# Feed-forward two before feed-forward one inside each block of a three-part transformer layer

## The chip, the cores and the metric

The kernel runs on all 8 cores of one Trainium2 chip. Each core takes 4 of the 32 sequences and works alone; the cores exchange nothing. The time is the device time of the slowest core, in microseconds (us), as a median over several runs. The trace shown was taken from one execution, on its slowest core.

## The reference

A sequence has 2048 rows of 1024 numbers (float32). The layer has three parts, each with a residual and a layer norm in front: a feed-forward product with a sign matrix, causal attention whose queries and keys are one 64-wide projection, and the same feed-forward product again.

```python
def _L0_ffn_ref(x, weight):
    return jnp.einsum('bsi,oi->bso', x, jnp.sign(weight))

def _L0_attn_ref(hidden_states, W_basis, W_v, b_v, W_o, b_o):
    latent = hidden_states @ W_basis.T
    v = hidden_states @ W_v.T + b_v          # 16 heads of 64
    scores = jnp.einsum('bqr,bkr->bqk', latent, latent) / sqrt(64)
    att = softmax(where(causal, scores, -inf))
    y = einsum('bqk,bhkd->bhqd', att, v)
    return y.reshape(B, T, C) @ W_o.T + b_o

x = x + 0.5 * _L0_ffn_ref(_layernorm(x), weight)      # feed-forward one
x = x + _L0_attn_ref(_layernorm(x), ...)              # attention
x = x + 0.5 * _L0_ffn_ref(_layernorm(x), weight)      # feed-forward two
```

## The kernel before, in words

Rows are worked in tiles of 128 and in blocks of two tiles; a core has 32 blocks (n = 0 to 31), 8 to a sequence, so block n holds tiles t = 2n and t + 1. Float32 operands are split into a high and a low bfloat16 part, and the attention attends over the normalised rows themselves, whose value and output matrices are multiplied into one beforehand (mh, ml). x_sb holds 8 tiles of x, which the three parts update in place.

Each engine's program is written out by hand, and semaphores tie them together. In block n TensorE runs: `attend(n)` (scores and attended rows over the i + 1 pairs of tiles of the sequence so far, i = n % 8), then for blocks 1 to 30 `ffn("f1", ...)` for tiles t + 2 and t + 3 (feed-forward one, one block ahead) and `ffn("f2", ...)` for tiles t - 2 and t - 1 (feed-forward two, one block behind), then `row_sums(n)`, `behind` (the product of the attended rows with mh and ml, two tiles, each in two halves), with `latents(n + 1)` between the second and the third half, and the norms and first scores of block n + 1 between the third and the fourth. A call of `ffn` is two groups, one for each half of the 1024 columns, of 16 matmuls each (L279).

All groups of `ffn` and `behind` share two PSUM banks, gb0 and gb1, in turn. `group_order()` numbers them, and `group_room(k)` (L242) makes group k wait until VectorE's `add_group` (L503), which adds a group's result to x_sb, is through with group k - 2.

VectorE, beside these additions, makes for each layer norm the statistics (`statistics`, L454 to L461; norm 1, 2 and 3 belong to the three parts) and the low parts. GpSimd raises the variance to the power -1/2 (`invert`, L834) and adds the output bias to x_sb (`add_bias`, L867, 128 x 1024). For norm 2, VectorE writes the normalised rows to n32 (`normalised`, L480), ScalarE makes their high part (`high_keys`, L711), and VectorE the low part (`low_keys`, L487), both in hst.

SP's queue carries all loads, stores and DMA transposes (`transpose(k, t)`, L928) in program order: a step whose semaphores are not there holds all steps behind it. Transposed tiles land in t1, t2 and t3, which `ffn("f1")`, `latents` and `ffn("f2")` read; each holds two tiles, so a transpose also waits for the last reader of its half. `latents(n + 1)` waits for the transposes of tiles t + 2 and t + 3 of norm 2:

```python
            def latents(n):
                bank = small_room(("lat", n))
                for r in range(2):
                    pe.wait_ge(d_t[2][r], 16 * (n + 1))
```

Of the kernel before, what the change touches and what calls it, by code (L numbers as in the profile page):

```python
# [21 lines left out]
LAST = NBLK - 1  # L22
# [11 lines left out]
def group_order():  # L34

    out = [("f1", t, h) for t in range(4) for h in range(2)]
    for n in range(NBLK):
        if 1 <= n < LAST:
            out += [("f1", 2 * n + 2 + t, h) for t in range(2) for h in range(2)]
        if 1 <= n < LAST:  # L40
            out += [("f2", 2 * n - 2 + t, h) for t in range(2) for h in range(2)]
        out += [("m", 2 * n + t, h) for t in range(2) for h in range(2)]
    out += [("f2", 2 * LAST - 2 + t, h) for t in range(4) for h in range(2)]
    return out
# [20 lines left out]
def build_program():  # L65
# [12 lines left out]
    with ExitStack() as _st:  # L78
# [150 lines left out]
        def _(pe):  # L229
# [40 lines left out]
            def ffn(which, t):  # L270
                k3 = 1 if which == "f1" else 3
                buf = t1 if which == "f1" else t3
                pe.wait_ge(d_t[k3][t % 2], 16 * (t // 2 + 1))
                for h in range(2):
                    k = GROUP[(which, t, h)]
                    group_room(k)
                    for low in range(2):
                        for c in range(NCH):
                            done = pe.matmul(gb[k % 2][:, :], chunk(buf, t, c, low),  # L279
                                             sgn[:, c * C + h * 512:c * C + (h + 1) * 512],  # L280
                                             start=(low == 0 and c == 0),
                                             stop=(low == 1 and c == NCH - 1))
                    done.then_inc(p_group, 1)
# [132 lines left out]
            for n in range(NBLK):  # L416
                attend(n)
                if 1 <= n < LAST:
                    for t in range(2):
                        ffn("f1", 2 * n + 2 + t)  # L420
                    for t in range(2):
                        ffn("f2", 2 * n - 2 + t)
                    row_sums(n)
                behind(2 * n, 0)
                if n == 0 or n == LAST:
                    row_sums(n)
                behind(2 * n, 1)
                if n < LAST:
                    latents(n + 1)
                behind(2 * n + 1, 0)  # L430
                if n < LAST:
                    norms(n + 1)
                    scores(n + 1, 0)
                behind(2 * n + 1, 1)
# [4 lines left out]
        def _(ve):  # L439
# [43 lines left out]
            def low_keys(t):  # L483
                o = (t % 16) * 2 * C
                ve.wait_ge(v_n32, t + 1)
                ve.wait_ge(a_hi[2], t + 1)
                ve.tensor_sub(hst[:, o + C:o + 2 * C], n32[:, :],  # L487
                              hst[:, o:o + C]).then_inc(v_lo[2], 1)

            def add_group(which, t, h):  # L490
                k, s = GROUP[(which, t, h)], t % 8
                ve.wait_ge(p_group, k + 1)
                if which == "f1":
                    ve.wait_ge(g_pw[1], t + 1)
                    scale = rs[1][:, s:s + 1]
                elif which == "f2":
                    ve.wait_ge(g_pw[3], t + 1)
                    scale = rs[3][:, s:s + 1]
                else:
                    ve.wait_ge(v_rz, t // 2 + 1)  # L500
                    ve.wait_ge(g_bd, t + 1)
                    scale = rz[:, t % 2:t % 2 + 1]
                ve.scalar_tensor_tensor(xt(t, h), gb[k % 2][:, :], scale, xt(t, h),  # L503
                                        ALU.mult, ALU.add).then_inc(v_group, 1)
# [126 lines left out]
            for n in range(NBLK):  # L631
                i, t = n % BPB, 2 * n
                if n:
                    add_group("m", t - 1, 1)
                    statistics(3, t - 1)
                if i >= 1:
                    low_exponentials(n, 1)
                if n:
                    low_centred(3, t - 1)
                for j in range(2, i + 1):  # L640
                    low_exponentials(n, j)
                low_attended(n)
                if 1 <= n < LAST:
                    add_group("f1", t + 2, 0)
                    add_group("f1", t + 2, 1)
                    statistics(2, t + 2)
                    add_group("f1", t + 3, 0)
                    normalised(t + 2)
                    low_keys(t + 2)
                    add_group("f1", t + 3, 1)  # L650
                    statistics(2, t + 3)
                    add_group("f2", t - 2, 0)
                    normalised(t + 3)
                    low_keys(t + 3)
                    add_group("f2", t - 2, 1)
                    if n + 2 <= LAST:
                        statistics(1, t + 4)
                    add_group("f2", t - 1, 0)
                    if n + 2 <= LAST:
                        low_centred(1, t + 4)  # L660
                    add_group("f2", t - 1, 1)
                    if n + 2 <= LAST:
                        first_norm(t + 5)
                if n == 0:
                    first_norm(4)
                    first_norm(5)
                reciprocals(n)
                add_group("m", t, 0)
                add_group("m", t, 1)
                statistics(3, t)  # L670
                if n < LAST:
                    join_latents(n + 1)
                low_centred(3, t)
                if n < LAST:
                    low_latents(n + 1)
                add_group("m", t + 1, 0)
                if n < LAST:
                    score_bias(n + 1)
                    low_exponentials(n + 1, 0)
            t = 2 * LAST + 1  # L680
# [8 lines left out]
        def _(ac):  # L689
# [112 lines left out]
            for n in range(NBLK):  # L802
                i, t = n % BPB, 2 * n
                if i >= 1:
                    exponentials(n, 1)
                if n:
                    high_centred(3, t - 1)
                for j in range(2, i + 1):
                    exponentials(n, j)
                high_attended(n)  # L810
                if 1 <= n < LAST:
                    high_keys(t + 2)
                    high_keys(t + 3)
                if n + 2 <= LAST:
                    high_centred(1, t + 4)
                    high_centred(1, t + 5)
                if n < LAST:
                    move_latents(n + 1)
                high_centred(3, t)
                if n < LAST:  # L820
                    high_latents(n + 1)
                    exponentials(n + 1, 0)
# [3 lines left out]
        def _(po):  # L826
# [53 lines left out]
            for n in range(NBLK):  # L880
                i, t = n % BPB, 2 * n
                if i >= 1:
                    accumulate(n, 1)
                if n:
                    invert(3, t - 1)
                for j in range(2, i + 1):
                    accumulate(n, j)
                if 1 <= n < LAST:
                    invert(2, t + 2)
                    invert(2, t + 3)  # L890
                if n < LAST:
                    add_bias(t + 2)
                    add_bias(t + 3)
                if n + 2 <= LAST:
                    invert(1, t + 4)
                    invert(1, t + 5)
                invert(3, t)
                if n < LAST:
                    accumulate(n + 1, 0)
# [3 lines left out]
        def _(sy):  # L903
# [63 lines left out]
            for n in range(NBLK):  # L967
                t = 2 * n
                if n:
                    transpose(3, t - 1)  # L970
                if 1 <= n and n + 2 <= LAST:
                    load(t + 4)
                    load(t + 5)
                if 1 <= n < LAST:
                    transpose(2, t + 2)
                    transpose(2, t + 3)
                    store(t - 2)
                if n + 2 <= LAST:
                    transpose(1, t + 4)
                if 1 <= n < LAST:  # L980
                    store(t - 1)
                if n + 2 <= LAST:
                    transpose(1, t + 5)
                transpose(3, t)
            transpose(3, 2 * LAST + 1)
            for t in range(2 * LAST - 2, 2 * LAST + 2):
# [29 lines left out]
```

## Time and profile before

| | us |
|---|---|
| median of three runs | 2635.15 |
| lowest run | 2634.77 |
| the profiled execution | 2629.46 |
| its span, slowest core (all cores 2625.0 to 2627.9) | 2627.9 |
| TensorE busy | 2566.3 (98%) |
| VectorE busy | 1292.8 (49%) |
| ScalarE busy | 543.5 (21%) |
| GpSimd busy | 434.1 (17%) |

In the profile PE is TensorE's matmuls, PEld its weight loads, DVE VectorE, ACT ScalarE, POOL GpSimd and SP the queue that issues the DMAs. L279 is line 279 of the kernel. An arrow in a row reads "writes <- reads", and brackets at its end give the idle time of the engine before it and what ended it. A line of a timeline can merge several instructions (x64); its length runs from the first start to the last end.

### The profile page before, as it was taken

What the parts mean: (1) busy time and instruction counts of PE and PEld (TensorE: products, weight loads), DVE (VectorE), ACT (ScalarE), POOL (GpSimd) and SP (SyncE); (2) the same over time, 40 slices, a digit from 0 to 9 for tenths busy, and PEclk for the clock granted to TensorE, in tenths of its full rate; (3) what the DMA queues carried; (4) which work ended last, traced back from release to release, by engine and by line L of the source; (5) the groups of instructions that cost most, each with busy time, mean ns of one, the idle gap of its engine ahead of it and who ended that gap; (6) DMA issues with size and microseconds to landing.
All of it is one profiled execution on the core that took longest, in us unless ns stands there. A gap on an engine that the chain in (4) does not pass through costs nothing.

```text
span 2627.9 us, 43379 instructions; the slowest of 8 cores (2625.0 to 2627.9 us)
## 1 busy us (share of the span) xinstructions
PE 2566.3 (98%) x15828; PEld 1505.2 (57%) x15828; DVE 1292.8 (49%) x2079; ACT 543.5 (21%) x779; POOL 434.1 (17%) x437
## 2 busy tenths in 40 slices
PE   7989999999999999999999999999999999999999
PEld 3455555665645556556655555666564555655664
DVE  6455554435365544454355555444536554455332
ACT  4222221122111222211221221122112122221110
POOL 0111111211111111212111111111121111111210
PEclk9999999999999999999999999999999999999999
DMA  7333322133143322322225332323214432332011
GB/s 222 73 65 81 81 64 67 40 73 66 34 110 82 78 51 65 81 57 42 64 57 105 81 81 57 73 41 73 57 33 105 90 70 59 73 81 57 17 41 49
DMA packets 422783, 183.57 MB, mean 70 GB/s; under 512 B 402993, under 2 KB 403121, under 8 KB 422578
## 3 DMA queue, kind: packets, MB, share of 16 engines
q1 hardware_dynamic: 421248, 180.39, 30.3%
q8 instruction: 134, 2.20, 0.3%
q14 instruction: 71, 0.58, 0.1%
q10 hardware_dynamic: 1330, 0.40, 0.1%
HBM read 46.54 MB, written 33.55 MB: 30 GB/s over the span
## 4 chain that ended last, share of the span: by engine, by line
PE 96%; DVE 2%; issue 1%; DMA 0%; ACT 0%; ACTq 0%; DVEq 0%; POOL 0%; POOLq 0%
PE gb L279 33%; PE zb L360 9%; PE zb L363 9%; PE zb L365 9%; PE gb L294 9%; PE gb L295 8%; PE gb L296 8%; PE ub L332 2%; PE ub L307 2%; PE ub L331 2%; DVE x_sb L503 1%; PE zb L236 1%; PE zb L238 1%; PE zb L237 1%; DVE n L480 1%
## 5 line engine op out<-in xcount | busy, mean ns | idle before, releaser
L279 PE MATMUL gb<-sgn,t 128*128 128x512 bf16 x4096 | 895.9, 379 | 28.6 <-DVE x_sb L503 28.6
L279 PEld LDWEIGHTS gb<-sgn,t 128*128 128x128 bf16 x4096 | 397.7, 98 | 512.9 <-issue 44.8
L360 PE MATMUL zb<-ph,hst 128*128 128x256 bf16 (+1 forms) x2304 | 603.9, 267 | 0.0
L363 PE MATMUL zb<-pl,hst 128*128 128x256 bf16 (+1 forms) x2304 | 602.8, 267 | 0.0
L365 PE MATMUL zb<-ph,hst 128*128 128x256 bf16 (+1 forms) x2304 | 601.1, 267 | 0.0
L294 PE MATMUL gb<-mh,zh 128*128 128x512 bf16 x1024 | 389.2, 380 | 9.1 <-DVE zl L509 9.1
L295 PE MATMUL gb<-ml,zh 128*128 128x512 bf16 x1024 | 388.8, 380 | 0.0
L296 PE MATMUL gb<-mh,zl 128*128 128x512 bf16 x1024 | 388.8, 380 | 0.0
L834 POOL TENSOR_TENSOR rs<-ve,mhalf 128x1 f32<-128x1 f32 x192 | 115.2, 600 | 1406.3 <-DVE ve L461 1406.3
L552 DVE TENSOR_TENSOR pl<-e_sb,ph 128x512 bf16<-128x512 f32 (+1 forms) x144 | 124.1, 862 | 333.9 <-ACT ph L760 333.9
L503 DVE SCALAR_TENSOR_TENSOR x_sb<-gb,rs,x_sb 128x512 f32<-128x512 f32 x256 | 191.2, 748 | 148.1 <-PE gb L279 147.9
L454 DVE BATCH_NORM_STATS2 bst<-x_sb 128x6 f32<-128x512 f32 x384 | 246.2, 682 | 13.9 <-DVE x_sb L503 0.9
L360 PEld LDWEIGHTS zb<-ph,hst 128*128 128x128 bf16 x2304 | 225.2, 98 | 34.6
L365 PEld LDWEIGHTS zb<-ph,hst 128*128 128x128 bf16 x2304 | 225.4, 98 | 23.2
L363 PEld LDWEIGHTS zb<-pl,hst 128*128 128x128 bf16 x2304 | 225.5, 98 | 22.7
L703 ACT ACTIVATE st<-x_sb,nm 128x1024 bf16<-128x1024 f32 x128 | 146.9, 1148 | 367.6 <-DVE nm L459 367.6
L468 DVE SCALAR_TENSOR_TENSOR st<-x_sb,mv,st 128x1024 bf16<-128x1024 f32 x128 | 164.4, 1284 | 115.8 <-ACT st L703 115.8
L503 DVE SCALAR_TENSOR_TENSOR x_sb<-gb,rz,x_sb 128x512 f32<-128x512 f32 x128 | 96.1, 751 | 248.6 <-PE gb L296 246.3
L750 ACT ACTIVATE e_sb<-ub,cb 128x512 f32<-128x512 f32 (+1 forms) x144 | 95.6, 664 | 562.9 <-PE ub L332 453.6
L711 ACT ACTIVATE hst<-n 128x1024 bf16<-128x1024 f32 x64 | 67.6, 1057 | 564.8 <-DVE n L480 564.8
L509 DVE TENSOR_TENSOR zl<-zb,zh 128x512 bf16<-128x512 f32 x128 | 79.5, 683 | 193.3 <-ACT zh L719 193.3
L294 PEld LDWEIGHTS gb<-mh,zh 128*128 128x128 bf16 x1024 | 102.9, 100 | 123.3 <-issue 10.2
(106 smaller groups left out, 1794.4 us busy)
## 6 DMA issues: line engine op xcount, KB each, us to landing
x_sb<-x_in SPq DMA_DIRECT2D x64, 512.0 KB, 4.7
y_out<-x_sb SPq DMA_DIRECT2D x64, 512.0 KB, 3.5
x_sb<-wo_t SPq DMA_DIRECT2D x8, 512.0 KB, 7.5
x_sb<-wv_n SPq DMA_DIRECT2D x8, 512.0 KB, 8.0
x_sb<-w_t SPq DMA_DIRECT2D x8, 512.0 KB, 6.3
t<-st SPq DMA_TRANSPOSE x128, 4.3
t<-hst SPq DMA_TRANSPOSE x64, 4.3
n<-wb_t ACTq DMA_DIRECT2D x1, 256.0 KB, 11.7
```

The lines of the kernel that those rows point to most:

```text
L279: done = pe.matmul(gb[k % 2][:, :], chunk(buf, t, c, low), sgn[:, c * C + h * 512:c * C + (h + 1) * 512], start=(low == 0 and c == 0), sto ...
L294: pe.matmul(gb[k % 2][:, :], zh[:, o:o + 128], mh[:, w], start=(c == 0), stop=False)
L295: pe.matmul(gb[k % 2][:, :], zh[:, o:o + 128], ml[:, w], start=False, stop=False)
L296: done = pe.matmul(gb[k % 2][:, :], zl[:, o:o + 128], mh[:, w], start=False, stop=(c == NCH - 1))
L360: pe.matmul(out, keys(2 * j + kt, 0, c), ph[:, cols], start=(first and c % 2 == 0), stop=False, skip_group_check=True)
L363: pe.matmul(out, keys(2 * j + kt, 0, c), pl[:, cols], start=False, stop=False, skip_group_check=True)
L365: done = pe.matmul(out, keys(2 * j + kt, 1, c), ph[:, cols], start=False, stop=last, skip_group_check=True)
L454: ve.bn_stats(bst[k][:, 6 * h:6 * h + 6], xt(t, h)).then_inc(v_bn[k], 1)
L468: ve.scalar_tensor_tensor(st[:, o + C:o + 2 * C], xt(t), mv[k][:, 2 * s:2 * s + 1], st[:, o:o + C], ALU.subtract, ALU.subtract).then_inc(v ...
L503: ve.scalar_tensor_tensor(xt(t, h), gb[k % 2][:, :], scale, xt(t, h), ALU.mult, ALU.add).then_inc(v_group, 1)
L552: ve.tensor_sub(pl[:, o:o + w], e_sb[:, o:o + w], ph[:, o:o + w]).then_inc(v_pl, 1)
L703: ac.activation(st[:, o:o + C], xt(t), AF.Identity, bias=nm[k][:, s:s + 1]).then_inc(a_hi[k], 1)
```

## The change

In blocks 1 to 30 the four groups of feed-forward two now come first, and those of feed-forward one follow. The numbering of the groups, TensorE, VectorE, ScalarE, GpSimd and SP all get the new order. Lines of the changed kernel are numbered up to 3 higher.

```diff
--- before.py
+++ after.py
@@ -36,9 +36,9 @@
     out = [("f1", t, h) for t in range(4) for h in range(2)]
     for n in range(NBLK):
         if 1 <= n < LAST:
+            out += [("f2", 2 * n - 2 + t, h) for t in range(2) for h in range(2)]
+        if 1 <= n < LAST:
             out += [("f1", 2 * n + 2 + t, h) for t in range(2) for h in range(2)]
-        if 1 <= n < LAST:
-            out += [("f2", 2 * n - 2 + t, h) for t in range(2) for h in range(2)]
         out += [("m", 2 * n + t, h) for t in range(2) for h in range(2)]
     out += [("f2", 2 * LAST - 2 + t, h) for t in range(4) for h in range(2)]
     return out
@@ -417,9 +417,9 @@
                 attend(n)
                 if 1 <= n < LAST:
                     for t in range(2):
+                        ffn("f2", 2 * n - 2 + t)
+                    for t in range(2):
                         ffn("f1", 2 * n + 2 + t)
-                    for t in range(2):
-                        ffn("f2", 2 * n - 2 + t)
                     row_sums(n)
                 behind(2 * n, 0)
                 if n == 0 or n == LAST:
@@ -641,17 +641,7 @@
                     low_exponentials(n, j)
                 low_attended(n)
                 if 1 <= n < LAST:
-                    add_group("f1", t + 2, 0)
-                    add_group("f1", t + 2, 1)
-                    statistics(2, t + 2)
-                    add_group("f1", t + 3, 0)
-                    normalised(t + 2)
-                    low_keys(t + 2)
-                    add_group("f1", t + 3, 1)
-                    statistics(2, t + 3)
                     add_group("f2", t - 2, 0)
-                    normalised(t + 3)
-                    low_keys(t + 3)
                     add_group("f2", t - 2, 1)
                     if n + 2 <= LAST:
                         statistics(1, t + 4)
@@ -660,11 +650,24 @@
                         low_centred(1, t + 4)
                     add_group("f2", t - 1, 1)
                     if n + 2 <= LAST:
-                        first_norm(t + 5)
+                        statistics(1, t + 5)
+                    add_group("f1", t + 2, 0)
+                    if n + 2 <= LAST:
+                        low_centred(1, t + 5)
+                    add_group("f1", t + 2, 1)
+                    statistics(2, t + 2)
+                    add_group("f1", t + 3, 0)
+                    normalised(t + 2)
+                    low_keys(t + 2)
+                    add_group("f1", t + 3, 1)
+                    statistics(2, t + 3)
+                    normalised(t + 3)
                 if n == 0:
                     first_norm(4)
                     first_norm(5)
                 reciprocals(n)
+                if 1 <= n < LAST:
+                    low_keys(t + 3)
                 add_group("m", t, 0)
                 add_group("m", t, 1)
                 statistics(3, t)
...
@@ -885,15 +888,15 @@
                     invert(3, t - 1)
                 for j in range(2, i + 1):
                     accumulate(n, j)
+                if n + 2 <= LAST:
+                    invert(1, t + 4)
+                    invert(1, t + 5)
                 if 1 <= n < LAST:
                     invert(2, t + 2)
                     invert(2, t + 3)
                 if n < LAST:
                     add_bias(t + 2)
                     add_bias(t + 3)
-                if n + 2 <= LAST:
-                    invert(1, t + 4)
-                    invert(1, t + 5)
                 invert(3, t)
                 if n < LAST:
                     accumulate(n + 1, 0)
@@ -971,16 +974,16 @@
                 if 1 <= n and n + 2 <= LAST:
                     load(t + 4)
                     load(t + 5)
-                if 1 <= n < LAST:
-                    transpose(2, t + 2)
-                    transpose(2, t + 3)
-                    store(t - 2)
                 if n + 2 <= LAST:
                     transpose(1, t + 4)
                 if 1 <= n < LAST:
-                    store(t - 1)
+                    store(t - 2)
                 if n + 2 <= LAST:
                     transpose(1, t + 5)
+                if 1 <= n < LAST:
+                    store(t - 1)
+                    transpose(2, t + 2)
+                    transpose(2, t + 3)
                 transpose(3, t)
             transpose(3, 2 * LAST + 1)
             for t in range(2 * LAST - 2, 2 * LAST + 2):
```

In the hunk left out, ScalarE's `high_centred(1, ...)` moves ahead of `high_keys`.

On VectorE, in the middle of a block, this stands from the addition of the fourth group of feed-forward one onwards (rs1 scales feed-forward one, rs3 feed-forward two, rz the attended rows; bst2 is norm 2's statistics). Before:

```order
L503 SCALAR_TENSOR_TENSOR x_sb<-gb1,rs1,x_sb 128x512
L454 BN_STATS bst2<-x_sb 128x6 x2
L456 BN_AGGR mv2<-bst2 128x2
L461 TENSOR_SCALAR ve2<-mv2 128x1
L503 SCALAR_TENSOR_TENSOR x_sb<-gb0,rs3,x_sb 128x512
L480 TENSOR_SCALAR n32<-x_sb,mv2,rs2 128x1024
L487 TENSOR_TENSOR hst<-n32,hst 128x1024
L503 SCALAR_TENSOR_TENSOR x_sb<-gb1,rs3,x_sb 128x512
L454 BN_STATS bst1<-x_sb 128x6 x2
```

Now:

```order
L503 SCALAR_TENSOR_TENSOR x_sb<-gb1,rs1,x_sb 128x512
L454 BN_STATS bst2<-x_sb 128x6 x2
L456 BN_AGGR mv2<-bst2 128x2
L461 TENSOR_SCALAR ve2<-mv2 128x1
L480 TENSOR_SCALAR n32<-x_sb,mv2,rs2 128x1024
L629 RECIPROCAL rz<-ub0 128x2
L487 TENSOR_TENSOR hst<-n32,hst 128x1024
L503 SCALAR_TENSOR_TENSOR x_sb<-gb0,rz,x_sb 128x512
L503 SCALAR_TENSOR_TENSOR x_sb<-gb1,rz,x_sb 128x512
```

The fourth group of feed-forward one was followed by an addition and more work for feed-forward two; it is now the last of the eight groups, and behind its normalised rows come the reciprocals and low part, and then the first addition of a "behind" group.

On SP, one block from the first transpose or store behind the loads of x (t1, t2, t3 are the transposed tiles of norm 1, 2 and 3). Before:

```order
L928 DMA_TRANSPOSE t2<-hst 128x16x128 x2
L913 DMA y_out<-x_sb 128x1024
L928 DMA_TRANSPOSE t1<-st1 128x16x128
L913 DMA y_out<-x_sb 128x1024
L928 DMA_TRANSPOSE t1<-st1 128x16x128
L928 DMA_TRANSPOSE t3<-st3 128x16x128 x2
```

Now:

```order
L931 DMA_TRANSPOSE t1<-st1 128x16x128
L916 DMA y_out<-x_sb 128x1024
L931 DMA_TRANSPOSE t1<-st1 128x16x128
L916 DMA y_out<-x_sb 128x1024
L931 DMA_TRANSPOSE t2<-hst 128x16x128 x2
L931 DMA_TRANSPOSE t3<-st3 128x16x128 x2
```

The two transposes of norm 2 (t2) stood ahead of the stores and of the transposes of norm 1; they now stand behind both, and directly ahead of those of norm 3.

## Rows read from the trace of the kernel before

**Rows 1.** The page: TensorE's busy time, and its granted clock in 40 slices
```profile
PE 2566.3 (98%) x15828; PEld 1505.2 (57%) x15828; DVE 1292.8 (49%) x2079; ACT 543.5 (21%) x779; POOL 434.1 (17%) x437
...
PEclk9999999999999999999999999999999999999999
```

**Rows 2.** Waits of TensorE, whole span: total us, times, longest us
```profile
PE gb L279 <- DVE x_sb L503: 28.6, 30, 1.3
...
PE gb L294 <- DVE zl L509: 9.1, 2, 7.4
```

**Rows 3.** Timeline, tiles 36 and 37, TensorE: start, us, instructions, idle before
```profile
1508.42 13.98 PE L279 MATMUL gb<-sgn,t 128*128 128x512 bf16 x64
...
1533.69 3.61 PE L279 MATMUL gb<-sgn,t 128*128 128x512 bf16 x16 [0.93 <-DVE x_sb L503]
...
1548.31 1.91 PE L307 MATMUL ub<-t,wcat 128*128 128x256 bf16 x16
```

**Rows 4.** The same block's timeline, VectorE
```profile
1519.79 0.80 DVE L480 TENSOR_SCALAR n<-x_sb,mv,rs 128x1024 f32<-128x1024 f32 x1
...
1521.90 1.23 DVE L487 TENSOR_TENSOR hst<-n,hst 128x1024 bf16<-128x1024 f32 x1 [1.31 <-ACT hst L711]
1523.04 0.74 DVE L503 SCALAR_TENSOR_TENSOR x_sb<-gb,rs,x_sb 128x512 f32<-128x512 f32 x1
...
1526.70 2.61 DVE L480 TENSOR_SCALAR n<-x_sb,mv,rs 128x1024 f32<-128x1024 f32 x1
1530.62 2.27 DVE L487 TENSOR_TENSOR hst<-n,hst 128x1024 bf16<-128x1024 f32 x1 [1.31 <-ACT hst L711]
1532.81 0.74 DVE L503 SCALAR_TENSOR_TENSOR x_sb<-gb,rs,x_sb 128x512 f32<-128x512 f32 x1
```

**Rows 5.** The same block's timeline, GpSimd
```profile
1525.90 0.55 POOL L834 TENSOR_TENSOR rs<-ve,mhalf 128x1 f32<-128x1 f32 x1 [6.83 <-DVE ve L461]
1526.41 2.35 POOL L867 TENSOR_TENSOR x_sb<-x_sb,bp 128x1024 f32<-128x1024 f32 x1
1529.45 2.35 POOL L867 TENSOR_TENSOR x_sb<-x_sb,bp 128x1024 f32<-128x1024 f32 x1 [0.69 <-DVE n L480]
```

**Rows 6.** SP: this block's last key transpose; landings of all; one landing alone
```profile
1533.06 2.02 SPq L928 DMA_TRANSPOSE t<-hst  x1
...
DMA to landing us min/median/max: 4.3/4.3/6.4
...
t<-hst SPq DMA_TRANSPOSE x1, 5.2
```

**Rows 7.** Timeline at the start, GpSimd and VectorE
```profile
143.13 2.34 POOL L867 TENSOR_TENSOR x_sb<-x_sb,bp 128x1024 f32<-128x1024 f32 x1
...
143.41 2.61 DVE L480 TENSOR_SCALAR n<-x_sb,mv,rs 128x1024 f32<-128x1024 f32 x1 [0.94 <-POOL rs L834]
```

**Rows 8.** Timeline, tiles 32 and 33, TensorE and SP
```profile
1376.53 13.98 PE L279 MATMUL gb<-sgn,t 128*128 128x512 bf16 x64
...
1401.81 3.61 PE L279 MATMUL gb<-sgn,t 128*128 128x512 bf16 x16 [0.94 <-DVE x_sb L503]
...
1415.98 1.91 PE L307 MATMUL ub<-t,wcat 128*128 128x256 bf16 x16
...
1378.89 2.61 SPq L928 DMA_TRANSPOSE t<-st  x1
...
1401.18 2.00 SPq L928 DMA_TRANSPOSE t<-hst  x1
```

**Rows 9.** Start: timeline of TensorE; windows: length, busy by engine, PEclk, DMA
```profile
121.90 0.27 PE L316 MATMUL ub<-sq,onesb 64*128 64x256 bf16 x1 [1.96 <-ACT sq L739]
...
123.30 15.67 PE L279 MATMUL gb<-sgn,t 128*128 128x512 bf16 x64
...
123.30:128.30 5.00, 5.00 (x17) 1.97 (x17) 1.21 (x2) 1.10 (x2) 3.31 (x3) 0.66 0.00 2
...
150.33:155.00 4.67, 4.67 (x12) 1.65 (x13) 3.27 (x8) 1.10 (x1) 0.55 (x1) 0.54 0.59 112
```

More of the change, by code:

```diff
@@ L810, in _ @@
                 high_attended(n)
+                if n + 2 <= LAST:
+                    high_centred(1, t + 4)
+                    high_centred(1, t + 5)
                 if 1 <= n < LAST:
@@ L813, in _ @@
                     high_keys(t + 3)
-                if n + 2 <= LAST:
-                    high_centred(1, t + 4)
-                    high_centred(1, t + 5)
                 if n < LAST:
@@ L887, in _ @@
                     accumulate(n, j)
+                if n + 2 <= LAST:
+                    invert(1, t + 4)
+                    invert(1, t + 5)
                 if 1 <= n < LAST:
@@ L893, in _ @@
                     add_bias(t + 3)
-                if n + 2 <= LAST:
-                    invert(1, t + 4)
-                    invert(1, t + 5)
                 invert(3, t)
```

## The prediction

> **What bounds the kernel now.** I read the page first. TensorE is busy 98% of the span, with the granted clock at full in every slice, VectorE 49% [rows 1]. So the time is TensorE's own work plus its idle time, and a reordering that issues the same matmuls can only change the idle time. The view of waits then says where TensorE waits: 28.6 us in 30 waits of at most 1.3 us, each in front of a feed-forward group and ended by VectorE's L503, the addition that frees one of the two banks gb; the other waits are single ones around the start and the end [rows 2]. All that a better order can give back is therefore about 29 us, 1.1%.
>
> The timeline of one block (tiles 36 and 37, two pairs already behind it) shows the mechanism. TensorE starts the eight feed-forward groups at 1508.42; the first four, feed-forward one, take 13.98 us and end at 1522.40; the eighth starts at 1533.69 after an idle 0.93 us; the latents start at 1548.31 [rows 3]. On VectorE the second normalised tile takes 2.61 us and its low part 2.27 us, where the low part of the tile before took 1.23 [rows 4]. These are the two that run while GpSimd adds the output bias, 2.35 us each [rows 5]. So the addition that the eighth group needs starts only at 1532.81.
>
> **What the change moves.** Each engine issues the same instructions, and TensorE the same kinds of matmul on the same banks. In each of the 30 blocks 1 to 30 the four groups of feed-forward two come first. Three things follow.
>
> 1. *The wait at the eighth group goes.* The slow pair, normalised and low part of tile t+3, now comes behind the additions of all eight feed-forward groups. What is late next would be the two groups of "behind", which need the additions of the seventh and eighth group. Those are done at the latest some 1.4 us after the feed-forward ends: the fourth group ends at 1522.40, its addition starts at 1523.04 and takes 0.74 [rows 3, 4], and only the second "behind" group needs it, about 5 us later. In the feed-forward two half VectorE has two statistics and two low parts of the next tiles to place, and it did this work beside groups of the same length before. Gain 28.6 us. Bounds: 0 (as much waiting elsewhere) to 28.6.
>
> 2. *The key transposes lose their cover.* The latents of block n+1 wait for both transposes of the normalised tiles t+2 and t+3. Before, four groups of feed-forward two lay between the last group of feed-forward one and the latents; now only row sums and two "behind" groups do. I take the chain from the block above, because it stays the same from its first link: the last feed-forward one group ends at 1522.40, its addition waits for the low part of t+2 (1521.90 + 1.23), then statistics, GpSimd's power until 1526.45, normalised until 1529.31, ScalarE's high part, for which VectorE waits 1.31 us, and the low part until 1532.89, and SP issues the transpose at 1533.06 [rows 4, 5, 6]. That is 10.66 us after the group's end. The one addition that stood between statistics and normalised, and is now moved ahead, shortens nothing: normalised cannot start before the power is there, and GpSimd goes from the power straight to its bias addition. At the start of the kernel, where normalised waited for the power with nothing else between, it started 0.28 us behind that addition (143.13, 143.41); in the block above it was 0.29 (1526.41, 1526.70), with the same 2.61 us [rows 7, 5, 4]. The reciprocal, now put before the low part, fits into the 1.31 us in which VectorE waits for ScalarE. From its issue a transpose lands after 4.3 us, in the minimum and the median over all of them, 6.4 at most [rows 6]. So keys are there 14.96 us after the last feed-forward group.
> The cover is the time from the end of the last feed-forward group to the latents: 1533.69 + 3.61 = 1537.30 to 1548.31, 11.01 us [rows 3]. Wait: 14.96 - 11.01 = 3.95 us. In a block that opens a sequence (n = 8, 16, 24; tiles 32 and 33 shown) the row sums have fewer matmuls: the cover was 10.56 us (1405.42, the end of its eight groups, to 1415.98), the chain 1376.53 + 13.98 = 1390.51 to 1401.18 + 4.3 = 1405.48, so the wait is 4.41 [rows 8]. Sum: 27 x 3.95 + 3 x 4.41 = 120 us. Bounds: the chain without any hold by GpSimd is (2.61 - 0.80) + (2.27 - 1.23) = 2.85 us shorter, a wait of 1.1 [rows 4]; a transpose that lands after 5.2 us, as one in the trace did [rows 6], makes it 4.9.
> Queued behind the waiting latents on TensorE are the other two "behind" groups, the norms and the scores. VectorE's low part of the tile for feed-forward two stands behind the latents' join, so its transpose is later by as much, but so is its reader. SP now holds, in this order, transpose and store of feed-forward two's and the next tiles until TensorE's sixth and eighth group, then the key transposes. At the eighth group's end it issues a transpose, a store and the first key transpose: which at 2.02 us for issuing one transpose [rows 6] are about 6 us even if the store took as long, done well before the last key tile is ready 10.66 us later, so the last key transpose starts alone. I cost the queue at nothing; if it were late, the case is the 4.9 above.
> Feed-forward two of tile t-1 now starts one half earlier. In the shortest block its transpose is issued at 1378.89 [rows 8], lands 4.3 later at 1383.2, and is needed at 1376.53 + half of 13.98 = 1383.5. That is bare cover, 0.3 us; three blocks are of that kind, and a microsecond in each would be 3 us. I take nothing.
>
> 3. *The clock after the new wait.* The trace has no idle time of 4 us with work close behind it, but has neighbours. Waits up to 1.3 us [rows 2] leave the granted clock at full in every slice [rows 1]. Behind the thin stretch before 123.3 (idle 1.96 us, then short matmuls), the clock fell in the dense work: 64 matmuls took 15.67 us where 13.98 is usual, and 5.00 us from 123.30 had a mean of 0.66 between the levels 1.2 and 2.4 GHz, a loss of 1.7 us [rows 9, 3]. Behind the 7.4 us wait the mean was 0.54 over 4.67 us, a loss of 2.1 [rows 2, 9]. Four idle microseconds lie between these two that both lost the clock, so I take the smaller loss in every block: 30 x 1.7 = 51 us. Bounds: 0 to 30 x 2.1 = 63.
> The Trainium skill (TensorE: Matmul & The Clock Gate, section "HAM oscillation — how this bites in real kernels") describes a loop whose matmul bursts wait for a DMA in each round and start each burst at the lower clock. By that rule the sum stands as it is; the traces bear it out at two places and show no counterexample as long as this wait. Without a fall the sum is that of the second case below.
>
> **Sum.** The profiled execution took 2629.5 us, its span 2627.9. 2629.5 - 28.6 + 120 + 51 = 2772. The median of the runs shown, 2635.2, is 5.7 above the profiled execution, so for the median 2777.6; I say 2778, 5.4% slower.
>
> **The rivals.** All in medians.
> - *The wait comes, the clock stays:* 2635.2 - 28.6 + 120 = 2727. For it: no row shows a plain idle time of 4 us. Against it: the fall behind a smaller one [rows 9].
> - *The transposes land later:* landing after 5.2 us because a transpose and a store are in the queues shortly before: 30 x 0.9 = 27 more, 2805. For it: a landing of 5.2 and a maximum of 6.4 [rows 6]. Against it: the last key transpose is issued long after them.
> - *Not slower: GpSimd no longer holds VectorE.* With no addition in front of it, normalised could get ahead of GpSimd's bias addition instead of behind it. The wait is then 1.1 us x 30 = 33, short enough to leave the clock (1.3 us did): 2635.2 - 28.6 + 33 = 2640, no change. It decides from the point at which normalised starts before GpSimd's addition does. Against it: at 143.13 the bias addition won by 0.28 us with nothing else between [rows 7].
> - *The wait is hidden and only the gain is left:* 2607, 1.1% faster. It needs a chain shorter by 3.95 us, more than the whole hold by GpSimd, so nearly nothing speaks for it.
>
> **How the numbers follow.** Forecast case 0.55, clock stays 0.20, later landing 0.12, no hold 0.10, hidden 0.03. The range takes the forecast, the clock rival (2727, less some microseconds of its own spread) and the later landing with the larger clock loss (2778 + 27 + 12 = 2817): 2720 to 2817, which leaves out 0.13 and something for costs not seen. A measurement of this kernel can tell about 2% from no change. That border is at 2688: the first three cases are slower, 0.87; the last two lie within 2%, 0.12 (one hundredth is put to faster for what I do not see, since all idle time that the order could remove is 29 us).
>
> **What would show it.** In the changed kernel's waits of TensorE, L279 behind L503 should be gone, and L307 (the latents) should wait about 30 times for 4 us, put down to the key transpose or to whatever released it. The granted clock should show dips behind each of these waits, and the groups of "behind" after the latents a longer mean than now. Normalised and the low part of t+3 should still take about 2.6 and 2.3 us. The forecast is wrong if the latents wait under 2 us, if a new wait stands in front of feed-forward two (its transpose or its statistics late), or if the clock stays at full.

## The result, and the profile after

The changed kernel takes 2786.3 us (median), 5.7% more than the kernel before: ratio 1.0572, 95% interval 1.0542 to 1.0603. Each median, here and below, has one run in it that fell in a slower state of the chip, which moves it by at most 1.5 us; the ratios are of the other runs alone. The forecast was 2778, the range 2720 to 2817.

From the page of the changed kernel: the span, the engines, the chain that ended last by engine, and the groups of the feed-forwards and the latents (name, count, busy us, mean ns, then idle before and what ended it).

```profile
span 2783.1 us, 43379 instructions; the slowest of 8 cores (2767.2 to 2783.1 us)
...
PE 2626.9 (94%) x15828; PEld 1528.6 (55%) x15828; DVE 1291.2 (46%) x2079; ACT 540.6 (19%) x779; POOL 435.0 (16%) x437
...
PE 79%; DVE 10%; DMA 5%; issue 3%; ACT 2%; POOL 1%; DVEq 0%; ACTq 0%; SPq 0%; POOLq 0%
...
L279 PE MATMUL gb<-sgn,t 128*128 128x512 bf16 x4096 | 891.3, 379 | 0.3 <-DMA t<-st 0.2
...
L307 PE MATMUL ub<-t,wcat 128*128 128x256 bf16 x512 | 98.0, 372 | 121.4 <-DMA t<-hst 119.8
```

TensorE issues the same 15828 matmuls, but its share has gone from 98% to 94% [rows 1], and a DMA stands in the chain. Its waits, in us, times and longest:

```profile
PE ub L307 <- DMA t<-hst: 119.8, 30, 4.4
...
PE gb L279 <- DMA t<-st: 0.2, 1, 0.2
```

The 28.6 us that the feed-forward groups waited for additions [rows 2] are gone; all that is left in front of them is 0.2 us for a transpose. In their place stand 30 waits of the latents on the key transposes, 119.8 us. The granted clock over the span was 0.998 on every core before. Now it is, by die:

```profile
die 0 (median of its cores): 2777.2 us, clock 0.974
die 1 (median of its cores): 2778.1 us, clock 0.974
```

The block of tiles 36 and 37, the one of [rows 3 to 6], on TensorE; the line of 128 matmuls is all eight groups:

```profile
1598.44 27.79 PE L279 MATMUL gb<-sgn,t 128*128 128x512 bf16 x128
...
1641.32 3.57 PE L307 MATMUL ub<-t,wcat 128*128 128x256 bf16 x16 [3.91 <-DMA t<-hst]
...
1644.68 0.63 PE L294 MATMUL gb<-mh,zh 128*128 128x512 bf16 x1
```

The eight groups run through. They end at 1598.44 + 27.79 = 1626.23, and the latents start at 1641.32, 15.1 us later, where 11.01 was enough before. VectorE in the meantime:

```profile
1625.73 1.23 DVE L487 TENSOR_TENSOR hst<-n,hst 128x1024 bf16<-128x1024 f32 x1 [1.31 <-ACT hst L714]
1626.88 0.75 DVE L503 SCALAR_TENSOR_TENSOR x_sb<-gb,rs,x_sb 128x512 f32<-128x512 f32 x1
...
1630.52 2.62 DVE L480 TENSOR_SCALAR n<-x_sb,mv,rs 128x1024 f32<-128x1024 f32 x1 [0.94 <-POOL rs L837]
...
1634.45 2.27 DVE L487 TENSOR_TENSOR hst<-n,hst 128x1024 bf16<-128x1024 f32 x1 [1.23 <-ACT hst L714]
```

These are the rows of [rows 4] again, with the same durations to 0.01 us, 1.23, 2.62 and 2.27. GpSimd's bias addition again starts just ahead of normalised, by 0.27 us:

```profile
1630.25 2.34 POOL L870 TENSOR_TENSOR x_sb<-x_sb,bp 128x1024 f32<-128x1024 f32 x1
```

SP's issue of the last key transpose, and the same transpose as the chain has it, from issue to landing:

```profile
1636.89 1.36 SPq L931 DMA_TRANSPOSE t<-hst  x1
...
1636.89 4.29 DMA t<-hst
```

From the end of the last group to the issue it is 1636.89 - 1626.23 = 10.66 us, the same 10.66 as before, and the landing takes 4.29 (4.28 to 4.49 over the 30 blocks). The latents start 0.14 us behind it. The granted clock (the number before the last two) during the wait, and behind it:

```profile
1637.20:1641.30 4.10, 0.20 (x1) 0.01 (x1) 2.64 (x7) 0.00 (x0) 0.55 (x1) 0.86 0.67 128
...
1641.30:1645.00 3.70, 3.69 (x17) 2.47 (x18) 0.00 (x0) 0.00 (x0) 0.00 (x0) 0.50 0.00 0
```

The clock is at half, 1.2 GHz, when the latents start. Their 16 matmuls take 3.57 us where 1.91 is usual [rows 3], and the first matmuls behind them 0.63.

### The profile page after: what moved, and what is told of

The parts are those of the page before. It is cut to its first block, busy times and chain, and to the rows that moved or that the text cites. A ratio compares the mean times of both kernels' runs of the same rounds, so it can differ in the third digit from the quotient of the medians.

```text
span 2783.1 us, 43379 instructions; the slowest of 8 cores (2767.2 to 2783.1 us)
## 1 busy us (share of the span) xinstructions
PE 2626.9 (94%) x15828; PEld 1528.6 (55%) x15828; DVE 1291.2 (46%) x2079; ACT 540.6 (19%) x779; POOL 435.0 (16%) x437
## 4 chain that ended last, share of the span: by engine, by line
PE 79%; DVE 10%; DMA 5%; issue 3%; ACT 2%; POOL 1%; DVEq 0%; ACTq 0%; SPq 0%; POOLq 0%
PE gb L279 28%; PE zb L360 9%; PE zb L363 9%; PE zb L365 8%; PE gb L294 5%; DMA t<-hst 5%; PE gb L295 5%; PE gb L296 4%; DVE n L480 4%; PE ub L307 4%; DVE hst L487 3%; ACT hst L714 2%; PE ub L332 2%; PE ub L331 2%; DVE bst L454 1%
## 5 line engine op out<-in xcount | busy, mean ns | idle before, releaser
L279 PE MATMUL gb<-sgn,t 128*128 128x512 bf16 x4096 | 891.3, 379 | 0.3 <-DMA t<-st 0.2
L279 PEld LDWEIGHTS gb<-sgn,t 128*128 128x128 bf16 x4096 | 399.7, 98 | 478.0 <-issue 3.6
L294 PE MATMUL gb<-mh,zh 128*128 128x512 bf16 x1024 | 400.8, 391 | 6.2 <-ACT zh L722 4.5
L295 PE MATMUL gb<-ml,zh 128*128 128x512 bf16 x1024 | 399.0, 390 | 0.0
L296 PE MATMUL gb<-mh,zl 128*128 128x512 bf16 x1024 | 396.8, 388 | 0.0
L307 PE MATMUL ub<-t,wcat 128*128 128x256 bf16 x512 | 98.0, 372 | 121.4 <-DMA t<-hst 119.8
L294 PEld LDWEIGHTS gb<-mh,zh 128*128 128x128 bf16 x1024 | 106.1, 104 | 128.2 <-issue 18.5
L296 PEld LDWEIGHTS gb<-mh,zl 128*128 128x128 bf16 x1024 | 102.6, 100 | 128.8 <-issue 13.8
```

Of the source, the lines that this page charges most:

```text
L279: done = pe.matmul(gb[k % 2][:, :], chunk(buf, t, c, low), sgn[:, c * C + h * 512:c * C + (h + 1) * 512], start=(low == 0 and c == 0), sto ...
L294: pe.matmul(gb[k % 2][:, :], zh[:, o:o + 128], mh[:, w], start=(c == 0), stop=False)
L295: pe.matmul(gb[k % 2][:, :], zh[:, o:o + 128], ml[:, w], start=False, stop=False)
L296: done = pe.matmul(gb[k % 2][:, :], zl[:, o:o + 128], mh[:, w], start=False, stop=(c == NCH - 1))
L307: done = pe.matmul(bank[:, 0:256], wcat[:, c * 128:(c + 1) * 128], t2[:, o:o + 256], start=(low == 0 and c == 0), stop=(low == 1 and c == ...
```

## The experiments

**1. The changed kernel without GpSimd's bias addition.**

```diff
                 if 1 <= n < LAST:
                     invert(2, t + 2)
                     invert(2, t + 3)
-                if n < LAST:
-                    add_bias(t + 2)
-                    add_bias(t + 3)
                 invert(3, t)
```

The two additions of the start and VectorE's wait for them go too.

> The changed kernel without GpSimd's addition of the output bias (the addition is left out; nothing takes its place). Theory: GpSimd's two additions hold VectorE's normalised and low part of the second key tile, 2.85 us in the chain; the latents then wait 1.1 us in place of 3.95, 33 us in all, too short to lower the clock: 2634.8 - 28.6 + 33 = 2639 us. Were the clock to fall behind waits of 1.1 us too: about 2690. Rival (the wait comes from the transposes and stores queued ahead on SP): the chain's length on VectorE does not matter, 2785.

Measured: 2640.7 us, ratio 1.0025 (1.0014 to 1.0036). TensorE's waits for keys:

```profile
PE ub L307 <- DMA t<-hst: 36.4, 30, 1.9
```

The dies' median spans and granted clocks in the same run:

```profile
die 0 (median of its cores): 2635.0 us, clock 0.999
die 1 (median of its cores): 2635.1 us, clock 0.999
```

The normalised and low part of the last key tile on VectorE, in the block of tiles 36 and 37:

```profile
1547.28 0.81 DVE L480 TENSOR_SCALAR n<-x_sb,mv,rs 128x1024 f32<-128x1024 f32 x1 [0.94 <-POOL rs L836]
...
1549.40 1.22 DVE L487 TENSOR_TENSOR hst<-n,hst 128x1024 bf16<-128x1024 f32 x1 [1.23 <-ACT hst L713]
```

Without the additions these two take 0.81 and 1.22 us in place of 2.62 and 2.27, and a wait is 1.2 us in the mean, where it was 4.0. So GpSimd's additions hold VectorE for 1.81 + 1.05 = 2.86 us of the chain. The waits are up to 1.9 us long, and the clock does not fall behind them.

**2. The kernel before without the bias addition.** The same lines are taken out.

> The kernel before, without GpSimd's addition of the output bias (left out). Theory: the 0.93 us in front of the eighth feed-forward group come from the same hold, so all 30 waits of L279 go: 2634.8 - 28.6 = 2606 us. Rival (VectorE has too much other work between the additions, the hold is not needed for the wait): 2635, unchanged.

Measured: 2598.1 us, ratio 0.9864 (0.9845 to 0.9883). All of TensorE's waits that are left:

```profile
PE zb L236 <- DVE hst L563: 20.3, 1, 20.3
PE gb L294 <- ACT zh L718: 4.5, 1, 4.5
PE ub L316 <- ACT sq L738: 2.0, 1, 2.0
PE gb L294 <- DVE zl L508: 1.7, 1, 1.7
PE ub L307 <- DVE bp L614: 1.6, 1, 1.6
PE ub L331 <- DVE x L525: 0.4, 1, 0.4
```

No wait of L279 is left: the hold by GpSimd made the 30 waits of the kernel before. The gain is 36 us, though, and not the 28.6 expected; the section after the experiments says where the rest lies.

**3. The changed kernel with the wait filled.**

```diff
             def latents(n):
                 bank = small_room(("lat", n))
+                if n >= 2:
+                    for r in range(18):
+                        pe.matmul(bank[:, :], onesb[:, :], sgn[:, 0:512], start=True, stop=True)
                 for r in range(2):
                     pe.wait_ge(d_t[2][r], 16 * (n + 1))
```

> The changed kernel with 18 extra matmuls of 512 columns (18 x 0.216 = 3.9 us) in front of the latents' wait in blocks 1 to 30; they write the latents' bank, which the latents then overwrite. The wait for the keys stays as long, but TensorE is busy in it. Theory: the granted clock stays at full and the rest of the change is left: 2634.8 - 28.6 + 120 = 2726 us, with waits of the latents of about 0.1 us. Rival (the further 60 us of the changed kernel are not the clock's but other new costs, such as slower VectorE or DMA work): 2785, unchanged.

Measured: 2723.0 us, ratio 1.0341 (1.0321 to 1.0362). What is left of the latents' waits:

```profile
PE ub L310 <- DMA t<-hst: 2.3, 6, 0.5
```

The inserted matmuls in the block of tiles 36 and 37, and the latents behind them (timeline of TensorE), then the granted clock in a window from there (the number before the last two):

```profile
1675.47 4.05 PE L304 MATMUL ub<-sgn,onesb 128*128 128x512 bf16 x18
1679.58 1.91 PE L310 MATMUL ub<-t,wcat 128*128 128x256 bf16 x16
```

```profile
1675.40:1686.00 10.60, 10.53 (x58) 5.41 (x56) 5.21 (x11) 2.44 (x5) 0.55 (x1) 1.00 0.27 53
```

TensorE does 540 more matmuls and the kernel is 61 us faster than the changed one (1.0572 - 1.0341 = 0.0231 of 2635). Keys come as late as before; only the idle time is filled. So 61 us of the changed kernel's loss are the clock's. The two intervals leave some 10 us on this difference, but the start times in the traces give the same: the 60 matmuls from the start of the latents on, summed over the 30 blocks, take 61.8 us longer in the changed kernel than in the kernel before.

**4. Feed-forward two split around feed-forward one**, on all engines; on TensorE and SP, against the changed kernel:

```diff
-                    for t in range(2):
-                        ffn("f2", 2 * n - 2 + t)
+                    ffn("f2", 2 * n - 2)
                     for t in range(2):
                         ffn("f1", 2 * n + 2 + t)
+                    ffn("f2", 2 * n - 1)
                     row_sums(n)
...
                 if 1 <= n < LAST:
                     store(t - 2)
+                    transpose(2, t + 2)
+                    transpose(2, t + 3)
+                    store(t - 1)
                 if n + 2 <= LAST:
                     transpose(1, t + 5)
-                if 1 <= n < LAST:
-                    store(t - 1)
-                    transpose(2, t + 2)
-                    transpose(2, t + 3)
```

On VectorE the addition of the second feed-forward two tile's first half stands between statistics and normalised of tile t+3, and its second half behind that tile's low part; norm 1 of tile t+5 follows.

> Feed-forward two split: its first tile comes first, then both tiles of feed-forward one, then its second tile, on all engines. Theory: two groups, 6.9 us, stand between the last feed-forward one group and the rest, so the cover of the key transposes is 11.0 + 6.9 = 17.9 us against a chain of 15.0: no wait of the latents, no fall of the clock. The addition of the last feed-forward group comes behind the held low part, some 1.4 us before the second behind group needs it: no wait there. 2606 us. Rival (VectorE's held chain is late for that behind group too, or the SP queue holds the transposes): 2620 to 2660.

Measured: 2598.5 us, ratio 0.9866 (0.9847 to 0.9885), faster than both kernels, with the bias addition in place; against the kernel before it is 1.3%, with 1 outside the interval, though less than the 2% that the prediction counts as a change. The block of tiles 36 and 37 on TensorE, eight groups without a break and the latents without a wait,

```profile
1492.66 27.79 PE L279 MATMUL gb<-sgn,t 128*128 128x512 bf16 x128
...
1531.45 1.91 PE L307 MATMUL ub<-t,wcat 128*128 128x256 bf16 x16
```

and when SP issues the last key transpose:

```profile
1524.21 1.92 SPq L930 DMA_TRANSPOSE t<-hst  x1
```

The transpose is issued 7.2 us before the latents start at 1531.45; it needs 4.3. The cover is there with 2.9 us to spare.

**5. The key transposes first on SP's queue.**

```diff
                 if 1 <= n < LAST:
                     store(t - 2)
+                    transpose(2, t + 2)
+                    transpose(2, t + 3)
                 if n + 2 <= LAST:
                     transpose(1, t + 5)
                 if 1 <= n < LAST:
                     store(t - 1)
-                    transpose(2, t + 2)
-                    transpose(2, t + 3)
```

> The changed kernel with one move on SP's queue alone: the two key transposes stand ahead of the next tile's transpose of norm 1 and of the second store, so nothing is issued in the 10 us before the last key transpose. Theory: that transpose is issued when its low part is ready and finds the queue empty in either order, so the latents wait 4.0 us as before: 2785 us, unchanged within 5 us. Rival (the transposes and stores issued at the end of the eighth group delay its landing): the wait falls by 0.5 to 1 us and the time to 2755 to 2770 or lower.

Measured: 2788.4 us, ratio 1.0585 (1.0563 to 1.0606), the changed kernel's time within the intervals.

```profile
PE ub L307 <- DMA t<-hst: 125.3, 30, 4.8
```

The wait does not fall; it is 0.2 us longer for each block. The queue in front of the last key transpose costs nothing. What has grown is the landing, in the block of tiles 36 and 37 from 4.29 to 4.48 us:

```profile
1635.59 4.48 DMA t<-hst
```

That the transpose and store which now follow at once lengthen it is likely, but no run separates that.

**6. The four calls alternating.** On TensorE:

```diff
                     for t in range(2):
                         ffn("f2", 2 * n - 2 + t)
-                    for t in range(2):
                         ffn("f1", 2 * n + 2 + t)
```

The other engines follow: feed-forward two's second tile stands between the two tiles of feed-forward one.

> The four calls alternate: first tile of feed-forward two, first of one, second of two, second of one, on all engines. Theory: only the place of the last feed-forward one tile counts, since the last key transpose ends the chain. The chain's first link gets shorter, because the addition of the last group no longer stands behind the low part of the tile before: it can start at the group's end, 0.6 us earlier. The latents then wait about 3.35 us 30 times, and the clock falls behind it as in the changed kernel: 2598 (no waits) + 30 x (3.35 + 0.16) + 55 to 60 = 2760 us. Rival (the wait depends on how much feed-forward work follows the first tile, or on both transposes coming together): the wait halves, 2700 or below.

Measured: 2764.4 us, ratio 1.0489 (1.0472 to 1.0507).

```profile
PE ub L306 <- DMA t<-hst: 106.0, 30, 3.9
```

Its block of tiles 36 and 37, TensorE and VectorE:

```profile
1584.57 27.79 PE L278 MATMUL gb<-sgn,t 128*128 128x512 bf16 x128
...
1627.00 3.21 PE L306 MATMUL ub<-t,wcat 128*128 128x256 bf16 x16 [3.48 <-DMA t<-hst]
```

```profile
1612.54 0.75 DVE L501 SCALAR_TENSOR_TENSOR x_sb<-gb,rs,x_sb 128x512 f32<-128x512 f32 x1 [1.25 <-PE gb L278]
```

The groups end at 1584.57 + 27.79 = 1612.36 and the last addition starts 0.18 us later, where it stood 0.65 us behind the group's end in the changed kernel (1626.23 to 1626.88). The wait is 3.48 us in this block, 3.53 in the mean, 0.46 less than in the changed kernel. That is the 0.47 by which the addition moved (0.6 was expected), so the first key tile, two groups earlier, gives nothing more: the last tile alone sets the end.

## Why the prediction was right, and where its sizes were off

**The chain and the cover (step 2)** held link by link: in the block shown 10.66 us to the issue and 4.29 to the landing, since the addition that went from between statistics and normalised, and the reciprocals that came in behind it, lie in time that VectorE waits anyway. One small link was left out: the latents start 0.14 us behind the landing, so they come 15.09 us after the last group in place of 11.01, a delay of 4.08 and not 3.95. That the idle time of 119.8 us meets the 120 so closely is luck, as idle time leaves out about as much of each wait (see the gain below). Experiments 1 and 6 shorten two of the chain's links by 2.86 and 0.47 us, and the wait falls by 2.8 and 0.46 us (119.8 - 36.4 and 119.8 - 106.0, over 30); experiment 4 lengthens the cover and the wait is gone. The rival of later landings falls with the landings themselves, 4.28 to 4.49 us in all 30 blocks, and with experiment 5. The rival without a hold was no property of the new order in these blocks: normalised started behind GpSimd's addition again, at 1630.52 behind 1630.25, with its full 2.62 us, and only taking the addition away gave the 2640 worked out for it.

**The clock (step 3)** fell, as the forecast case had it, but this term was too small: 51 us, from 1.7 for each wait, where experiment 3 shows 61, or 2.0 for each. Of the two neighbours of [rows 9], 1.7 and 2.1, the step took the smaller, and the price is nearer the larger. The latents of five blocks in the chain, start and length of their 16 matmuls:

```profile
1436.38 3.57 PE ub L307 x16
...
1499.64 3.08 PE ub L307 x16
...
1567.45 2.64 PE ub L307 x16
...
1641.32 3.57 PE ub L307 x16
...
2236.07 1.91 PE ub L307 x16
```

On this core 29 of the 30 take between 2.3 and 3.57 us; the one at 2236.07 takes the usual 1.91, though it too had waited. In 18 blocks the latents run at the lower clock from their first matmul. In 11, those of 1567.45 among them, they start at the full clock, which falls 0.5 to 1.3 us later (the number before the last two is the granted clock):

```profile
1567.45:1569.00 1.55, 1.55 (x12) 1.27 (x13) 0.00 (x0) 0.00 (x0) 0.00 (x0) 0.82 0.05 11
1569.00:1571.00 2.00, 2.00 (x9) 1.03 (x7) 0.14 (x1) 0.76 (x2) 0.00 (x0) 0.50 0.00 0
```

The Trainium skill (TensorE: Matmul & The Clock Gate, section "HAM oscillation — how this bites in real kernels") describes matmul bursts that wait for a DMA in each round and start at the lower clock. The trace agrees as to the fall in 29 of 30 rounds, and as to the start in 18.

**The gain (step 1)** was mis-sized, and its upper bound was wrong: 28.6 us was the idle time in the profile, and removing these waits gave 35 us (experiment 4, 0.0134 of 2635) and 36 (experiment 2). Most of the difference can be read from the rows of before. The eighth group started 1533.69 - 1508.42 = 25.27 us after the first, and without a break 112 matmuls take 24.17: in the changed kernel 128 of them, the last shown with 0.379 us, take 27.79, so (27.79 - 0.379) / 127 = 0.2158 us from start to start. A wait of 0.93 us idle thus cost 1.10. A matmul's row ends 0.16 us after the next one could have started (0.379 - 0.216), and idle time is counted from there. Over 30 waits that is 33 us. The rest lies at the start of the kernel, where the step had put nothing: the bias addition that ran beside normalised there [rows 7] now comes later in GpSimd's order, normalised takes 0.81 us in place of 2.61, and the waits of L294 come to 4.5 and 1.7 us, in the changed kernel as in experiment 2, where they were 9.1 [rows 2], 2.9 more. The new waits carry the same 0.16 us: from experiment 4 to experiment 3 it is 0.0475 of 2635 = 125 us, against 119.8 of idle time and 30 x 0.16 = 5.

The sum as measured is therefore -35 + 125 + 61 = 151 us, 5.7%; the forecast's was -28.6 + 120 + 51 = 142. The errors of the first two terms, -6 and +5, nearly cancel, which is luck: about as much was missed on the 30 waits that came as on those that went. The clock's error, +10, makes the rest of the 8 us by which the median was missed.

**Nothing new in front of feed-forward two.** The bare cover of the three shortest blocks held: 0.2 us of waits for its transposes in all.

## What to carry to other kernels

When a kernel's matmul engine is nearly always busy, price a reordering by latency chains: for each producer that is moved later, time from its last matmul to the landing of what the next reader needs, and compare it with the work left in between. A consumer's slack may be filled with either half of a movable piece of work, so split that work around the producer before choosing one side; here one tile on either side removed both waits. And look at what a wait does to the clock: here waits of about 4 us cost half as much again as their idle time, 61 us on 120, and waits of up to 1.9 us nothing of the kind.

## What the runs showed of the hardware that was not expected

Idle time in the profile understates what a wait in a stream of 512-column matmuls costs, by about 0.16 us each (0.93 read, 1.10 lost; the profile models the ends of matmuls). GpSimd's addition did not slow VectorE's operation in proportion: normalised ended 0.55 us behind the end of the 2.35 us addition it had started 0.29 us after, in the kernel before (1529.31 and 1528.76), so it looks stopped for nearly all of it. And filling an idle wait with useless matmuls made the kernel faster, by 2.0 us a block. Waits of up to 1.9 us (experiment 1) left the clock alone, waits of 3.5 us (experiment 6) brought it down 30 times of 30, waits of about 4 us (the changed kernel) 29 times.
